# Local and latent attention of a gated transformer block in one program instead of two

## The diff under test

Both functions become one, `window_and_latent`, with one block. SBUF is taken as a few large areas, and each tile of the second part lies on one of the first part that is dead by then, with a wait for its last reader. The weights of the second part are loaded once the last scores are multiplied; ScalarE prepares the first inputs of the rank-16 step; eight of the ahead jobs stand in TensorE's order between the last value products, and the last four output projections stand between the first query products. The moments of tiles 8 to 15 move from ScalarE, before the second part, to VectorE, in its first eight units. Two of the last Y tiles are split differently over the last units.

```diff
+        wq_sb, ht = m_qk(0, [CH, QH * HD1]), m_qk(CH * QH * HD1, [2, CH, 2 * P])
+        kt = m_s0(0, [2 * KV, NB // 2, 4, TOK], HD1)
+        qt = m_prod(0, [2, NB, QH, TOK], HD1)
+        v = m_v(0, [2, NB, KV * HD1])
+        ot, wo_sb = m_s1(0, [2 * HC, G, P]), m_o(0, [KV * HC, DIM])
+        big_ps = [s_ps[:, s, :] for s in range(2)]
+        sc_ps, pv_ps = ([o_ps[k][:, s, :] for s in range(2)] for k in range(2))
+        p_ps = w_ps
-        ahead = [("LT", 0, 0), ("LT", 0, 1), ("LH", 0), ("LT", 1, 0), ("LT", 1, 1), ("LW", 0), ("LH", 1), ("LO", 0, 0),
-                 ("LO", 0, 1), ("LW", 1), ("LO", 1, 0), ("LO", 1, 1), ("T", 0, 0), ("T", 0, 1), ("V", 0, 0), ("K", 0, 0),
-                 ("K", 0, 1), ("V", 0, 1)] + [("Q", 0, p) for p in range(6)] + [("T", 1, 0), ("T", 1, 1)]
+        ahead = [("LT", 0, 0), ("LT", 0, 1), ("LH", 0), ("LT", 1, 0), ("LT", 1, 1), ("LW", 0), ("LO", 0, 0), ("LO", 0, 1),
+                 ("LH", 1), ("T", 0, 0), ("T", 0, 1), ("LW", 1), ("V", 0, 0), ("K", 0, 0), ("LO", 1, 0), ("V", 0, 1),
+                 ("LO", 1, 1), ("K", 0, 1)] + [("Q", 0, p) for p in range(6)] + [("T", 1, 0), ("T", 1, 1)]
 # sync: after the scores of group 3, load_weights(); after the last gathers
+            for s in range(2):
+                sp.wait_ge(kv_stored[s], 16 * TILES)
+            sp.wait_ge(wo_done, 3 * GT)
+            load_keys(0)
+            load_keys(1)
+            sp.wait_ge(multiplied, first_value[GROUPS - 1] + 16)
+            load_values(0)
+            load_values(1)
+            sp.wait_ge(wo_done, TILES)
+            sp.dma_start(wo_sb, wo).then_inc(wo_in, 16)
 # scalar, after the copy of value product d of group 3
+            def beside(d):
+                if d == 0:
+                    for i in range(2):
+                        first_inputs(0, i)
+                if d == 1:
+                    take_input(0, 0)
+                    take_input(0, 1)
+                if d == 2:
+                    for i in range(2):
+                        first_inputs(1, i)
+                if d in (3, 4):
+                    take_input(1, d - 3)
+                if d == 4:
+                    take_weighted(0)
 # tensor
+            beside = {1: ahead[0:2], 2: ahead[2:3], 3: ahead[3:4], 4: ahead[4:6], 5: ahead[6:7], 6: ahead[7:8]}
+            left = ahead[8:]
             for d in range(HD):
                 values(g, d)
                 if d >= 4:
                     project_out(GT * (g - 1) + d - 4)
-            for i in range(GT):
-                project_out(GT * g + i)
+                for job in beside.get(d, ()):
+                    does[job[0]](*job[1:])
+            for job in left:
+                does[job[0]](*job[1:])
+                if job[0] == "Q" and job[2] < GT:
+                    project_out(GT * g + job[2])
 # vector
+                if d == 2:
+                    dve.wait_ge(std2_ready, 1)
+                    own.done(V.reciprocal(rstd[:, 0:2 * GT], rstd[:, 0:2 * GT]))
+                    V.scalar_tensor_tensor(nmr[:, 0:2 * GT], mv[:, 0:2 * GT, 0], -1.0, rstd[:, 0:2 * GT], ALU.mult, ALU.mult)\
+                     .then_inc(nmr2_ready, 1)
+                if d == 4:
+                    choose(0)
+            add_lora(0, 0)
+            add_lora(0, 1)
+            late_variance(0)
+            add(GT * g - 1)
+            choose(1)
+            for s in range(2):
+                dve.wait_ge(kv_stored[s], 16 * TILES)
+            latents(0)
 # the units
+                if u < 2 * GT:
+                    dve.wait_ge(added, 2 * GT + u + 1)
+                    moments(2 * GT + u)
```

More of the change, by code:

```diff
@@ L140, in window_attention @@
[L140 to L148, removed]
+        row_sum, nmean, spread = sb("row_sum", [P, TILES]), sb("nmean", [P, TILES]), sb("spread", [P, TILES])
@@ new lines, in window_and_latent, with shared, part @@
+        padded = nc.dram_tensor("padded", (TILES, P, TPAD), F32, kind="Internal").ap()
+        waste = kept[:, 0:DIM]
+        def shared(name, size):
+            whole = sb(name, [P, size])
+            def part(start, shape, rows=P):
+                n = 1
+                for m in shape:
+                    n *= m
+                assert start + n <= size, (name, start + n, size)
+                flat = whole[0:rows, start:start + n]
+                names = "abcd"[:len(shape)]
+                if len(shape) == 1:
+                    return flat
+                return flat.rearrange(f"p ({' '.join(names)}) -> p {' '.join(names)}", **dict(zip(names, shape)))
+            return part
@@ new lines, in window_and_latent @@
+        v_sb, xn, cond = m_in(0, [2, TPAD]), m_in(2 * TPAD, [2, DIM]), m_in(2 * TPAD + 2 * DIM, [2, DIM])
+        ct = m_in(2 * TPAD + 4 * DIM, [2, CH, P])
+        k_out = m_in(2 * TPAD + 4 * DIM + 2 * CH * P, [2, HC * P])
+        v_out = m_in(2 * TPAD + 4 * DIM + 2 * CH * P + 2 * HC * P, [2, KV * HD1])
+        v_h, tree = m_v(0, [HD, HPAD]), m_v(HD * HPAD, [4, HALF])
+        prod = m_prod(0, [SLOTS, WQ * DIM])
+        S = [m_s0(0, [WINDOW, HALF]), m_s1(0, [WINDOW, HALF])]
+        o_sb, back = m_o(0, [HD, DIM]), m_o(HD * DIM, [2, 2, DIM])
@@ new lines, in window_and_latent @@
+        wq_sb, ht = m_qk(0, [CH, QH * HD1]), m_qk(CH * QH * HD1, [2, CH, 2 * P])
+        place, spots = 0, []
+        for shape in ([CH, RANKS], [DIM], [LORA_E], [2, DIM], [2, CH, P], [2, P], [2, P], [2], [2, LORA_E], [2], [3, 2], [3, 2],
+                      [2, DIM], [3, 2, P]):
+            spots.append(m_in(place, shape))
+            for i, n in enumerate(shape):
+                size = n if i == 0 else size * n
+            place += size
+        ra_sb, bw_sb, desc, xn1, xt, wh, wht, best, among, chosen, npeak, sums, xn2, probs = spots
@@ new lines, in window_and_latent, with fillers @@
+        for t, slot, counts in ((TILES - 4, UNITS - GU - 3, (2,) * 6), (TILES - 3, UNITS - GU + 4, (2, 2, 2, 2, 2, 1, 1)),
+                                 (TILES - 2, UNITS - 4, (2,) * 6)):
+            for i, n in enumerate(counts):
+                projected[slot + i] = ("Y", t, sum(counts[:i]), sum(counts[:i]) + n)
+        whole = {u: t for u, (_, t, _, end) in projected.items() if end == HC * G}
+        def fillers(g, s):
+            n, m = g + 1, g + 2
+            at_slot = {0: [("V", n, 0), ("LT", m, 0)], 1: [("LT", m, 1), ("Q", n, 0)], 2: [("K", n, 0)],
+                       3: [("K", n, 1), ("LH", m)], 7: [("LW", m), ("Q", n, 1)], 8: [("V", n, 1), ("LO", m, 0)],
+                       9: [("Q", n, 2), ("LO", m, 1)], 10: [("Q", n, 3)], 11: [("Q", n, 4)], 12: [("Q", n, 5)],
+                       13: [("T", m, 0)], 14: [("T", m, 1)]}
+            return [projected[u] for u in (g * GU + s,) if u in projected] + [job for job in at_slot.get(s, ()) if job[1] < NG]
@@ new lines, in window_and_latent @@
+        for job in jobs:
+            use = job[:2] if job[0] == "Y" else job
+            if use not in turn:
+                last_bank = 1 - (last_bank if held is None else held)
+                turn[use] = last_bank, used[last_bank]
+                used[last_bank] += 1
+                held = last_bank if use != job else held
+            if use == job or job[3] == HC * G:
+                ended[use] = len(ended) + 1
+            if use != job and job[3] == HC * G:
+                last_bank, held = held, None
@@ L223, in _, with freed, done @@
+        block = stack.enter_context(nc.Block())
+        def freed(engine, use):
+            engine.wait_ge(big_free[turn[use][0]], turn[use][1] + 1)
+        def done(engine, use):
+            engine.wait_ge(big_done, ended[use])
+            return big_ps[turn[use][0]], big_free[turn[use][0]]
         @block.sync
@@ L274, in _ @@
                         gather_outputs(g - 2, 2 + wq)
+                if g == GROUPS - 1:
+                    load_weights()
                 if g >= 1:
@@ L284, in _ @@
                 gather_outputs(GROUPS - 1, i)
+            for s in range(2):
[8 more added lines that the diff above has]
+            sp.dma_start(wo_sb, wo).then_inc(wo_in, 16)
+            sp.wait_ge(act_own, 5 * 2 * GT)
+            for dst, src in consts:
+                sp.dma_start(dst, src).then_inc(const_in, 16)
+            for n in range(2, NG):
+                sp.wait_ge(scored, GU * (n - 1))
+                load_keys(n)
+                sp.wait_ge(pv_done, 2 * NB * (n - 1))
+                load_values(n)
         @block.gpsimd
@@ L387, in outputs, with late_deviation, take_input @@
                         take_kv(n)
+                    if g == GROUPS - 2:
+                        before(d)
+                    if g == GROUPS - 1:
+                        beside(d)
+            def late_deviation(n):
+                act.wait_ge(var2_ready, n + 2 + (n >= 2))
+                nc.scalar.activation(rstd[:, 2 * n:2 * n + 2], rstd[:, 2 * n:2 * n + 2], ACT.Sqrt).then_inc(std2_ready, 1)
+            def take_input(n, i):
+                ps, free = done(act, ("LT", n, i))
```

(272 more changed lines are left out.)

438 lines of the change are left out of this document (86 added, 352 removed).

## The computation

```python
x = x + tanh(g_xattn[0]) * _L0_xattn_ref(_layernorm(x), ctx, Wq, bq, Wk, bk, Wv, bv, Wo, bo)  # window of 16
x = x + tanh(g_ffn[0])   * _L0_ffn_ref(_layernorm(x), route_w, A, Bw)      # rank-16 expert, one of 8
x = x + tanh(g_xattn[1]) * _L1_xattn_ref(_layernorm(x), ctx, Wq, Wk, Wv, Wo)  # 16 heads of 96
x = x + tanh(g_ffn[1])   * _L1_ffn_ref(_layernorm(x), ...)                 # 16 experts, top 2, and a shared one
```

## Where the time went without the edit

| | before |
|---|---|
| median time | 1418.81 us (1416.9 to 1424.35) |
| the profiled execution: time, span | 1419.16 us, 1417.3 us |
| TensorE busy, of the span | 1275.3 us (90%) |
| VectorE busy | 729.3 us (51%) |
| ScalarE busy | 507.9 us (36%) |
| mean granted TensorE clock | 0.968 |

### Profiler output for the unedited kernel

The page is one execution under the profiler, slowest core; times in us unless marked ns, Lnnn a source line. Parts: engine busy times, 40 slices in busy tenths (PEclk is TensorE's granted clock), DMA queues, the critical chain, the costliest instruction groups (busy, mean ns, idle before and its releaser), DMA issues. The chain is left out here.

```text
span 1417.3 us, 20949 instructions
## 1 busy us (share of the span) xinstructions
PE 1275.3 (90%) x7801; PEld 815.3 (58%) x7802; DVE 729.3 (51%) x1187; ACT 507.9 (36%) x1414; POOL 94.0 (7%) x104
## 2 busy tenths in 40 slices
PE   5989979879876799999999999999999898999997
PEld 1444635535643587666676766666765344677753
DVE  5968986998994414334343433333434366222227
ACT  4444224222224245434353433424343220344420
POOL 0000000000000000000000000000000001466620
PEclk9989999989988899999999999999999999999999
DMA  7313153042043800000000000000000482345555
GB/s 269 97 52 101 35 110 83 20 80 72 2 92 71 249 1 1 12 11 12 12 7 17 1 23 1 12 12 12 12 1 1 176 351 86 122 164 167 171 205 213
DMA packets 51188, 111.13 MB, mean 78 GB/s; under 512 B 6048, under 2 KB 26912, under 8 KB 49696
## 3 DMA queue, kind: packets, MB, share of 16 engines
q1 hardware_dynamic: 28000, 57.52, 13.9%
q10 hardware_dynamic: 15424, 27.27, 5.6%
q0 software_dynamic: 7680, 25.17, 5.3%
HBM read 69.96 MB, written 31.59 MB: 72 GB/s over the span
## 5 line engine op out<-in xcount | busy, mean ns | idle before, releaser
L1102 DVE TENSOR_REDUCE npeak<-s_ps 128x2 f32<-128x256 f32 x128 | 54.2, 424 | 327.2 <-PE s_ps L982 326.9
L956 PE MATMUL big_ps<-ht,wq_sb 128*128 128x256 f32 x768 | 178.8, 389 | 11.6 <-DVE X L1088 11.5
L968 PE MATMUL big_ps<-wo_sb,ot 128*128 128x512 f32 x384 | 176.3, 598 | 4.3 <-DVE ot L1097 4.3
L956 PEld LDWEIGHTS big_ps<-ht,wq_sb 128*128 128x128 f32 x768 | 146.4, 195 | 33.0 <-DVE X L1088 12.5
L842 ACT ACTIVATE probs<-s_ps,npeak 128x128 f32<-128x128 f32 x256 | 91.6, 363 | 192.9 <-DVE npeak L1102 192.2
L595 DVE TENSOR_TENSOR prod<-q_sb,k_sb 128x2048 f32<-128x2048 f32 x64 | 142.3, 2286 | 20.3 <-PE s_ps L479 14.7
L609 DVE TENSOR_TENSOR prod<-S,v_h 128x2048 f32<-128x2048 f32 x64 | 142.0, 2287 | 11.6 <-PE o_ps L496 7.6
L496 PE MATMUL o_ps<-prod,ident 64*64 64x256 f32 x2048 | 123.4, 397 | 20.8 <-issue 11.0
L496 PEld LDWEIGHTS o_ps<-prod,ident 64*64 64x64 f32 x2048 | 80.5, 140 | 64.5 <-issue 22.1
L968 PEld LDWEIGHTS big_ps<-wo_sb,ot 128*128 128x128 f32 x384 | 68.7, 191 | 69.8 <-issue 64.5
L982 PEld LDWEIGHTS s_ps<-kt,qt 96*128 96x128 f32 x512 | 73.6, 192 | 36.0 <-issue 32.2
(11 more groups left out here) (255 smaller groups left out, 1881.9 us busy)
## 6 DMA issues: line engine op xcount, KB each, us to landing
wr<-in_w_routed ACTq DMA_DIRECT2D x4, 3072.0 KB, 22.2
wr<-z_rows SPq DMA_DIRECT2D x8, 1024.0 KB, 11.9
back<-o_sb SPq DMA_DIRECT2D x20, 256.0 KB, 5.8
v_h<-padded SPq DMA_DIRECT2D x8, 544.0 KB, 7.1
padded<-v_sb SPq DMA_DIRECT2D x16, 264.0 KB, 2.7
cond<-in_ctx ACTq DMA_DIRECT2D x16, 256.0 KB, 2.8
ct<-in_ctx_t ACTq DMA_DIRECT2D x16, 256.0 KB, 2.7
out<-X SPq DMA_DIRECT2D x8, 512.0 KB, 3.4
```

Of the source, the lines that this page charges most:

```text
L956: last = nc.tensor.matmul(ps[:, j * 2 * P:(j + 1) * 2 * P], wq_sb[:, c, k * P:(k + 1) * P], ht[:, n % 2, c, :], start=(c == 0), stop=(c == ...
L968: last = nc.tensor.matmul(ps[:, :], ot[:, t % 2, k // G, k % G, :], wo_sb[:, k, :], start=(k == 0), stop=(k == HC * G - 1))
L1102: V.tensor_reduce(npeak[:, u % 3, :], s_ps[u % 2][:, 0:2 * P].rearrange("p (g s) -> p g s", g=2), AX_X, ALU.max, negate=True).then_inc(pea ...
```

## Measured

The kernel now needs 3.3% less time.

The kernel became faster: 1372.98 us (1370.36 to 1377.1) against 1420.43 us measured beside it, ratio 0.9668 with a 95% interval of 0.9628 to 0.9708. The forecast range began at 1395 us. The profiled execution took 1370.76 us, its span 1368.9 us.

What follows compares the result with a forecast made beforehand. TensorE was taken to bound the kernel from the first scores on, with 21.8 us idle at the border before. 21.8 - 6 - 1.5 + 2 - 1 = 15 us, rounded up to 16, gave 1402.5 us, range 1395 to 1412.

Steps and rivals of the forecast that it cites:

- a gain of 16 us: Border before the latent attention's first scores: the terms sum to 15 us, rounded up because moment work leaves the path.
- TensorE stays the bound engine, so an earlier start moves the end nearly one for one: From the latent attention's first scores, at 519.10 us, TensorE was taken as the bound engine to the end.
- the gain is the idle time alone: Between 440 and 520 us TensorE idles 21.8 us; no matrix work is taken away, so only this can be gained.
- The idle time that stays at the border: Of 21.8 us about 6 remain, for the chain from rank-16 output through moments and square root to first transposed latents.
- The new stall at the first inputs: About 1.5 us of TensorE waiting, since ScalarE makes the first inputs only after the third value product.
- Faster matrix work at full clock: At the border, where the granted clock was partly 0.66 and 0.83, faster matrix work gives back about 2 us.
- The extra moments and table loads in the first units: VectorE's extra moments and the table loads among the first units cost about 1 us.
- little fits there for free: Between the value products TensorE already works 18.76 of 20 us beside a full VectorE, so rank-16 jobs gain little there.
- The way to the other side: Waits for handed-over SBUF and PSUM among last value products and first units eat the gain: about 1428 us; slower, chance 0.05.

## Looking back

### Why the prediction was right in its direction and wrong in its size

The forecast was 1402.5 us with at most 1412 and at least 1395; the kernel took 1372.98 against 1420.43 us before. The main cause of the outcome is the schedule of two PSUM banks in the units of the latent attention: which bank the job behind a finished output projection gets, and how early VectorE empties that bank. The units became 29.2 us shorter; putting these two edits back one at a time costs 28.3 of them. Beside it stands the border between the two attentions, 20.8 us, of which a few can be the spread of single executions. The forecast counted a gain of 16 us, all of it at the border, and put the units' schedule at nothing without a reason.

- **From the first scores on "TensorE stays the bound engine, so an earlier start moves the end nearly one for one", and "the gain is the idle time alone", that of the border.** This step failed. The start did move the end one for one, but the stretch behind it was not full: TensorE waited there 11 times, 21.0 us in all, for VectorE to add a finished projection to X before its PSUM bank could be used again, and after 3 of these waits the granted clock fell as well. The change gives the job behind such a projection the other bank, and does the add one unit earlier where the query product would wait for it. With these scheduling edits alone, in two blocks, the kernel took 1391.71 us; with the merge alone, the units scheduled as before, 1398.49 us. With the old bank choice put back alone the kernel took 1383.05 us and the units 11.0 us more; with every add put back to one unit later, and nothing else, 1389.22 us and 17.3 us more. Both waits could be read before the change: the page's list of costliest groups (busy time and mean, then idle time before and what ended it) gave 11.5 us of idle time of the query products and 9.5 us of the value products to exactly this add:

```profile
L956 PE MATMUL big_ps<-ht,wq_sb 128*128 128x256 f32 x768 | 178.8, 389 | 11.6 <-DVE X L1088 11.5
L933 PE MATMUL big_ps<-wv_sb,ht 128*128 128x384 f32 x128 | 46.1, 505 | 11.4 <-DVE X L1088 9.5
```

- **The idle time that stays at the border, about 6 us.** Right: from 440 us to the first scores 5.0 us stay of 21.7. With the stall below, the forecast had the idle time fall by 14.3 us; up to the first scores it fell by 14.1, from 88.7 to 74.6 us.
- **The new stall at the first inputs, 1.5 us.** Too small: TensorE waited 3.5 us for them, as ScalarE makes them only after the third value product.
- **Faster matrix work at full clock, 2 us.** Too small: TensorE's busy time up to the first scores fell from 430.5 to 423.7 us, 6.7 us, with the granted clock between 440 us and the first scores up from 0.89 to 0.97. This makes most of the difference between 16 us forecast and 20.8 us found at the border. How much of it is the change and how much spread stays open: with the edits of the units alone, and everything ahead of the first scores as before, TensorE was busy there for 434.4 us, 4.0 us longer than before.
- **The extra moments and table loads in the first units, 1 us.** Not seen: with the old schedule the units took 583.9 us in the merged program and 584.9 us before.
- **Of the rank-16 jobs put between the value products, "little fits there for free".** Right. With those jobs moved behind the value products the kernel took 1374.62 us, no change that can be measured. The border's gain so comes from what was changed besides: the input no longer waits for the block's end, the weights are loaded ahead, and the gather of the last outputs runs behind query products. How it divides among these was not tried apart.
- **The way to the other side, handed-over SBUF and PSUM lining up the engines.** It did not come: no wait for a handed-over area stands among TensorE's waits at the border, the longest new one being the 3.5 us for the first inputs, and the units lost nothing.

### What to carry to other kernels

Read every hunk of a large diff for its place in the schedule, also those that look like renaming; here two edits of a few lines, a bank's choice and the time of an add, were worth 28.3 us, and the restructuring around them 20.8 us. An engine that is 95% busy still has its waits listed by who ended them: a wait of the same length that returns once in every group is a candidate, and with two rotating buffers it is worth asking which buffer the job behind a long holder gets, and where in the other engine's order the release stands. Work put beside a full engine is no gain by itself; only the wait that it fills is.

### What the runs showed of the hardware

The granted clock of TensorE can fall after a short wait in otherwise dense work. Before the change, in 4 us stretches around a 2.29 us wait for the add (columns as in the section on the result), it went from 1.00 to 0.61 and came back:

```profile
616.00:620.00 4.00, 4.00 (x36) 1.98 (x34) 0.29 (x1) 0.00 (x0) 0.00 (x0) 1.00 0.00 0
620.00:624.00 4.00, 1.71 (x9) 1.44 (x8) 2.22 (x6) 1.34 (x6) 0.00 (x0) 0.97 0.00 0
624.00:628.00 4.00, 4.00 (x15) 3.28 (x14) 0.00 (x0) 0.18 (x1) 0.00 (x0) 0.61 0.00 0
628.00:632.00 4.00, 4.00 (x18) 2.47 (x17) 2.62 (x7) 2.23 (x8) 0.00 (x0) 1.00 0.01 2
```

So part of the 624 to 628 us stretch ran at the lower of the two levels, 1.2 GHz, and the 16 query matmuls took 5.38 us where they take 3.62 us at full clock. The same 2.29 us wait came five times; the matmuls behind it took 5.38 us three times and 3.69 us twice. In the merged program with the units scheduled as before it came five times too, and there they took 5.38 us twice and 3.69 us three times. Behind the six waits of 1.58 us the eight value matmuls always took 2.82 us. So a wait of 2.29 us cost up to 1.76 us more in slower matmuls behind it, and whether it did varied. With the late add put back alone, TensorE's busy time in the units grew by 5.9 us beside 11.5 us of waits, with the bank choice put back alone by 1.5 us beside 9.5. The Trainium skill, "TensorE: Matmul & The Clock Gate" (A second HAM failure mode: psum-queue depth-cycling), tells of a kernel whose cycling through PSUM banks left TensorE short idle times and a clock that went up and down; the trace agrees that a short wait for a PSUM bank can take the clock down, after 3 of 5 waits of 2.29 us here, though these stand about 80 us apart.
